# Two-layer graph network on one core: steps taken from the loop counter, whole-group one-hots, 36 dense strips

## The diff under test

The steps of layer 0 and of the last block now take the group from the loop counter as long as there are whole rounds of six groups (M = 624 groups), with the window's base read from a row in SBUF in each step; the last group and every further window of a group stand in a small table, worked off in extra rounds. The one-hot of a group is one DVE instruction that reads the targets and the negated base directly, and in the last block a second one multiplies the weights in; ACT's copies of offsets and weights are gone. In layer 0 ACT issues the loads of the 64 features, products have three buffers in place of two, and the layernorm output of a block of nodes is made one round earlier. The dense strips go from 40 to 36, with the groups of the four strips added to the gathered ones. Of the scatters of target scores 60 are issued beside z, and seven of the last block's scatters between its gathers.

```diff
+THALF = 3
+TRING = 2 * THALF
...
+SOON = 3
...
-DENSE_STRIPS = 40
-EARLY = 136
-MIDDLE = 24
-LATE = 205
+DENSE_STRIPS = 36
+EARLY = 148
+MIDDLE = 25
+LATE = 168
...
+    SURE = -(-DT // P) - 1
+    APART = 6
+    assert GC + SURE * APART <= n_groups
...
-    most_steps = n_groups + n_nodes // W
-    most_iter = -(-most_steps // RING)
...
-    step_cols = -(-(most_iter * RING + 2 * RING) // P)
+    M = n_groups // RING * RING
+    assert M % TRING == 0 and (M - G0) % TRING == 0
+    most_extra = n_groups - M + n_nodes // W
+    most_x = -(-most_extra // RING)
+    most_tx = -(-most_extra // TRING)
+    most_iter = M // RING + most_x
+    assert n_groups > M and x_blocks <= M // RING
+
+    x_room = max(x_blocks + 2 * CH, most_iter + 1)
+    step_cols = -(-(most_extra + 3 * TRING) // P)
     n_table = step_cols * P
...
+        neg_base = tensor(whole, "neg_base", [P, n_groups + n_table])
+        base_row = tensor(whole, "base_row", [1, n_groups], I32)
...
+        def extra_rounds(eng):
+            return eng.value_load(counts[0:1, 4:5], min_val=1, max_val=most_x)
+
+        def base_at(eng, g):
+            return eng.value_load(base_row[0:1, bass.ds(g, 1)], min_val=0, max_val=n_nodes - 1)
+
+        def entry_at(eng, s, least=0):
+            return eng.value_load(step_gb[0:1, bass.ds(s, 1)], min_val=least * 2 ** NODE_BITS,
+                                  max_val=last_g * 2 ** NODE_BITS + spare)
...
+        def jump_scatter(pool, b):
+
+            pool.indirect_dma_start(jump, bass.IndirectOffsetOnAxis(ap=jump_at[:, b:b + 1], axis=0),
+                                    q_node[:, 1, b:b + 1], None).then_inc(jumps_set, 16)
...
-                product = tensor(c, "product", [P, 2, TILES, K64])
-                minus_base = tensor(c, "minus_base", [P, n_table])
-                offs = tensor(c, "offs", [P, RING, TILES])
+                product = tensor(c, "product", [P, HALF, TILES, K64])
...
-                    with sp.Fori(0, n) as i:
-                        ahead = steps_from(mybir.EngineType.SP, i * RING + RING, RING)
+                        load(u, u)
+                    with sp.Fori(0, M // RING - 1) as i:
                         for u in range(RING):
 
                             sp.wait_ge(embedded, i * RING + (u + 1))
                             alone(sp)
-                            load(ahead[u], u)
-                            sp.wait_ge(product_set, i * RING + (u + 1))
+                            load(i * RING + (u + RING), u)
...
-                            pool.tensor_tensor(product[:, u % 2, :, :], edge_f[:, u, :, :], v_all, ALU.mult).then_inc(product_set, 1)
-
-                        pool.wait_ge(h0_set, i + 1)
-                        alone(pool)
-                        block_x = xn[:, bass.ds(i, 1), :].rearrange("p a d -> p (a d)")
-                        pool.tensor_tensor(block_x, block_x, h0[:, :], ALU.add).then_inc(h0_added, 1)
+                            pool.tensor_tensor(product[:, u % HALF, :, :], edge_f[:, u, :, :], v_all, ALU.mult).then_inc(product_set, 1)
+                            if u == 0:
+                                pool.wait_ge(h0_set, i + 1)
+                                alone(pool)
+                                block_x = xn[:, bass.ds(i, 1), :].rearrange("p a d -> p (a d)")
+                                pool.tensor_tensor(block_x, block_x, h0[:, :], ALU.add).then_inc(h0_added, 1)
...
-                        g = group_of(act, entry)
-                        act.activation(offs[:, u, :], dst_e[:, bass.ds(g * TILES, TILES)], ACT.Identity,
-                                       bias=minus_base[:, bass.ds(s, 1)]).then_inc(offset_set, 1)
-
-                    act.wait_ge(const0, 4)
-                    first = steps_from(mybir.EngineType.Activation, 0, RING)
+                    def next_h0(r):
+
+                        act.wait_ge(h0_added, r + 1)
+                        alone(act)
+                        act.activation(h0[:, :], xn[:, bass.ds(r + 1, 1), :].rearrange("p a d -> p (a d)"), ACT.Relu,
+                                       bias=shift0[:, bass.ds(r + 1, 1)], scale=rstd0[:, bass.ds(r + 1, 1)]).then_inc(h0_set, 1)
+
                     for u in range(RING):
-                        offset(first[u], u, u)
...
-                        ahead = steps_from(mybir.EngineType.Activation, i * RING + RING, RING)
+                    with act.Fori(0, M // RING - 1) as i:
                         for u in range(RING):
                             s = i * RING + u
 
                             act.wait_ge(summed, s + 1)
                             silu(s + 1, u + 1)
-                            act.wait_ge(hot_set, s + 1)
+                            act.wait_ge(product_set, s + 1)
                             alone(act)
-                            offset(ahead[u], i * RING + (u + RING), u)
-
-                        act.wait_ge(h0_added, i + 1)
-                        alone(act)
-                        act.activation(h0[:, :], xn[:, bass.ds(i, 1), :].rearrange("p a d -> p (a d)"), ACT.Relu,
-                                       bias=shift0[:, bass.ds(i, 1)], scale=rstd0[:, bass.ds(i, 1)]).then_inc(h0_set, 1)
...
+                    def one_hot(u, g, col):
+
+                        v.scalar_tensor_tensor(out=hot[:, u], in0=dst_e[:, bass.ds(g * TILES, TILES)].unsqueeze(2).to_broadcast([P, TILES, W]),
+                                               scalar=neg_base[:, bass.ds(col, 1)], in1=cols[:, :, :], op0=ALU.add,
+                                               op1=ALU.is_equal).then_inc(hot_set, 1)
...
+                    def finish(s, u, g, b):
+
+                        v.wait_ge(summed, s + 2)
+                        v.wait_ge(added, s + RING)
+                        v.tensor_tensor(acc[:, bass.ds(b, W)], acc[:, bass.ds(b, W)], ps_s[u][0:H + 1, 0:W],
+                                        ALU.add).then_inc(added, 1)
+                        v.wait_ge(product_set, s + 1)
+                        v.wait_ge(r_set, s + HALF)
+                        alone(v)
+                        v.tensor_reduce(r_e[:, bass.ds(g * TILES, TILES)], product[:, u % HALF, :, :], AX.X,
+                                        ALU.add).then_inc(r_set, 1)
...
-                    with v.Fori(0, n) as i:
-                        steps = steps_from(mybir.EngineType.DVE, i * RING, RING)
+                    with v.Fori(0, M // RING - 1) as i:
                         for u in range(RING):
                             s = i * RING + u
-
-                            one_hot(s + HALF, u + HALF)
-                            b = base_of(v, steps[u])
-
-                            v.wait_ge(summed, s + 2)
-                            v.wait_ge(added, s + RING)
-                            v.tensor_tensor(acc[:, bass.ds(b, W)], acc[:, bass.ds(b, W)], ps_s[u][0:H + 1, 0:W],
-                                            ALU.add).then_inc(added, 1)
-                            g = group_of(v, steps[u])
-                            v.wait_ge(product_set, s + 1)
-                            v.wait_ge(r_set, s + 2)
-                            alone(v)
-                            v.tensor_reduce(r_e[:, bass.ds(g * TILES, TILES)], product[:, u % 2, :, :], AX.X,
-                                            ALU.add).then_inc(r_set, 1)
+                            b = base_at(v, s)
+                            one_hot((u + HALF) % RING, i * RING + (u + HALF), i * RING + (u + HALF))
+                            finish(s, u, s, b)
...
                     pool.sem_inc(q_set, UNROLL)
-                    with pool.Fori(0, chunks // UNROLL) as i:
-                        for u in range(UNROLL):
-                            t = i * UNROLL + u
-
-                            pool.wait_ge(z_set, t + 3)
-                            alone(pool)
-                            pool.tensor_copy(q_node[:, :, bass.ds(t * CH, CH)],
-                                             z_out[:, u, :, D:Q].rearrange("p k q -> p q k")).then_inc(q_set, 1)
+                    for t in range(chunks):
+
+                        pool.wait_ge(z_set, t + 3)
+                        pool.tensor_copy(q_node[:, :, t * CH:(t + 1) * CH],
+                                         z_out[:, t % UNROLL, :, D:Q].rearrange("p k q -> p q k")).then_inc(q_set, 1)
+                        pool.wait_ge(q_set, t + (UNROLL + 1))
+                        for b in range(t * SOON, (t + 1) * SOON):
+                            jump_scatter(pool, b)
 
                 @block.scalar
                 def _(act):
...
                 def _(pool):
                     pool.iota(high_row[:, :], [[1, HI]], 0, 0, allow_small_or_imprecise_dtypes=True).then_inc(look_const, 1)
-                    for b in range(x_blocks):
-                        pool.indirect_dma_start(jump, bass.IndirectOffsetOnAxis(ap=jump_at[:, b:b + 1], axis=0),
-                                                q_node[:, 1, b:b + 1], None).then_inc(jumps_set, 16)
```

(125 more changed lines are left out.)

224 lines of the change are left out of this document (115 added, 109 removed).

## The program it belongs to

```python
dst = jnp.minimum((12500 * uniform(400000) ** 2.0).astype(int32), 99999)   # then sorted, src with it
...
h = relu(layernorm(x))
# layer 0: per edge silu(attr16 @ W_emb + b_emb) @ W_lin + b_lin, summed over the edges of a target
x = x + h + segment_sum(edge_emb, dst)
h = relu(layernorm(x))
# layer 1: attention
z_node = h @ Wn.T;  z_edge = edge_attr_64 @ We.T
logits = z_node[src] @ a_src + z_node[dst] @ a_dst + z_edge @ a_e
e = leaky_relu(logits, 0.2)
alpha = softmax of e over the edges of each target
x = x + h + segment_sum(alpha[:, None] * z_node[src], dst)
```

## Baseline

| what | value |
|---|---|
| median time of 3 runs | 4894.37 us (4890.46 to 4896.33) |
| the profiled execution's own time | 4899.31 us |
| its span | 4897.7 us |
| PE busy | 3577.7 us (73%) |
| DVE busy | 3589.6 us (73%) |
| ACT busy | 1103.7 us (23%) |
| POOL busy | 3012.3 us (62%) |
| granted PE clock, 245 to 1347 us (layer 0) | 0.98 |
| granted PE clock, 2730 to 4000 us (dense block) | 0.84 |
| granted PE clock, 4300 to 4700 us (last block) | 0.99 |

### Profiler output for the unedited kernel

The page is one execution under the profiler, slowest core; times in us unless marked ns, Lnnn a source line. Parts: engine busy times, 40 slices in busy tenths (PEclk is TensorE's granted clock), DMA queues, the critical chain, the costliest instruction groups (busy, mean ns, idle before and its releaser), DMA issues. The chain is left out here.

```text
span 4897.7 us, 134923 instructions
## 1 busy us (share of the span) xinstructions
PE 3577.7 (73%) x30741; PEld 3046.3 (62%) x30741; DVE 3589.6 (73%) x17012; ACT 1103.7 (23%) x3510; POOL 3012.3 (62%) x3121
## 2 busy tenths in 40 slices
PE   0077777777743777777761099999999996888887
PEld 0055555555543566666651089998988895766775
DVE  4466666566643999999988088888888885777776
ACT  0033333333332000000000022222222222333332
POOL 0065555555503777777778777777777777777210
PEclk9599999999957777766665578988898887999998
DMA  2244444444413477777771433333433335888767
GB/s 102 88 113 115 114 117 113 116 112 117 114 73 115 110 209 209 211 208 209 210 204 63 160 105 108 108 107 105 108 105 110 105 108 164 285 287 287 206 199 233
DMA packets 509945, 726.57 MB, mean 148 GB/s; under 512 B 100437, under 2 KB 362978, under 8 KB 508636
## 3 DMA queue, kind: packets, MB, share of 16 engines
q1 hardware_dynamic: 371292, 504.62, 32.8%
q0 software_dynamic: 79744, 161.60, 14.6%
q10 hardware_dynamic: 58774, 59.17, 3.5%
HBM read 553.76 MB, written 171.14 MB: 148 GB/s over the span
## 5 line engine op out<-in xcount | busy, mean ns | idle before, releaser
L954 POOL DMA_INDIRECT gath<-z_table,src_g x2125 | 2112.8, 994 | 659.2 <-issue 641.2
L1037 PE MATMUL ps_q<-q_part,low_hot 128*128 128x98 bf16 x9375 | 726.1, 249 | 287.5 <-DVE low_hot L1069 274.8
L1037 PEld LDWEIGHTS ps_q<-q_part,low_hot 128*128 128x128 bf16 x9375 | 610.9, 122 | 402.7 <-DVE low_hot L1069 402.7
L1448 PE MATMUL ps_a<-high_hot,low_hot 128*128 128x98 f32 x4608 | 817.9, 334 | 23.0 <-DVE high_hot L1491 7.4
L1077 DVE SCALAR_TENSOR_TENSOR picked<-high_row,high_e,ps_q 128x98 bf16<-128x98 f32 x3125 | 788.4, 312 | 24.9 <-PE ps_q L1037 1.8
L1448 PEld LDWEIGHTS ps_a<-high_hot,low_hot 128*128 128x128 f32 x4608 | 722.0, 230 | 118.5 <-issue 43.5
L577 POOL TENSOR_TENSOR product<-edge_f,v_edge 128x320 f32<-128x320 f32 x630 | 618.5, 1001 | 280.2 <-DVE r_e L690 270.4
L1491 DVE TENSOR_SCALAR high_hot<-count_row,digit_c,alpha_c 128x98 f32<-128x98 f32 x2304 | 785.0, 341 | 0.0
L1490 DVE TENSOR_SCALAR low_hot<-count_row,digit_c 128x128 f32<-128x128 f32 x2304 | 648.2, 281 | 130.8 <-PE ps_a L1448 64.4
L638 PEld LDWEIGHTS ps_s<-hot,hid 128*65 128x65 f32 x6300 | 474.5, 142 | 322.7 <-ACT hid L590 203.3
L1700 DVE TENSOR_SCALAR hot<-cols,offs,alpha_s 128x64 f32<-128x64 f32 x2145 | 523.3, 325 | 184.1 <-ACT alpha_s L1642 82.8
(11 more groups left out here) (304 smaller groups left out, 2660.6 us busy)
## 6 DMA issues: line engine op xcount, KB each, us to landing
rows<-stage SPq DMA_DIRECT2D x432, 320.0 KB
edge_f<-in_ea SPq DMA_DIRECT2D x636, 160.0 KB, 2.2
low_b<-lo_tab SPq DMA_DIRECT2D x625, 160.0 KB
stage<-gath SPq DMA_DIRECT2D x229, 320.0 KB
stage<-gath ACTq DMA_DIRECT2D x136, 320.0 KB
gath<-z_table,src_g POOLq DMA_INDIRECT x2125
ea<-in_ea SPq DMA_DIRECT2D x636, 40.0 KB, 1.8
stage<-gath POOLq DMA_DIRECT2D x60, 320.0 KB
```

The costliest lines, as they stand in the source:

```text
L954: pool.indirect_dma_start(rows[:, j, :], None, z_table, bass.IndirectOffsetOnAxis(ap=src_g[:, t:t + 1], axis=0)).then_inc(rows_in, 16)
L1037: ins = pe.matmul(ps_q[u][:, j * HI:(j + 1) * HI], low_hot[:, u, j * P:(j + 1) * P], q_part[:, k, :], start=(k == 0), stop=(k == 2))
L1448: pe.matmul(ps_a[k // QUAD % 4][:, at:at + HI], low_hot[:, k % HOTS, :], high_hot[:, k % HOTS, :], start=True, stop=True).then_inc(piece_d ...
```

## Forecast, written ahead of the run

TensorE was taken to bound the dense block and fill most of each step elsewhere, with waits as the rest. From 4894 us, dense block -140, layer 0 -70, last block +30, setup and softmax -2 gave 4712; predicted 4710, 4620 to 4800.

## Measured

Run time went down by 3.7%.

The kernel after takes 4711.64 us (median of 4 runs, 4710.01 to 4714.85), the kernel before 4895.35 us (4 runs): a ratio of 0.9625, 95% interval 0.9609 to 0.9642. The profiled execution spans 4708.4 us, against 4897.7 us before: 189.3 us less (the medians differ by 183.7 us).

What follows compares the result with a forecast made beforehand.

Steps and rivals of the forecast that it cites:

- Layer 0: First loop over edge groups: fewer waits for hid and ea cut the step from 1.78 to 1.67 us, 70 us less.
- Dense block: Large matmuls, bound by TensorE: 36 strips for 40 give 16 batches for 18, at 70 us each, 140 us less.
- 1.78 us a step, TensorE busy for 1.55 of it: Layer 0 before the change: 700/393 us a step, TensorE busy 1.55 us, the rest waiting for hid and ea.
- Last block: Final gather-and-sum block: 450 steps instead of 426 at 1.66 us, 747 us against 728; 30 us added.
- near 765 us: Last block: GpSimd's gathers, 655 us, and nine scatters following at about 10 us may end the block then.
- 104 groups at 6.3 us: Last block: GpSimd gathers 104 groups instead of 60, each five gathers of 0.95 us and 0.3 idle, 655 us.
- The setup: Start of the kernel: the smaller step table saves about 8 us.
- the strongest way to slower: Register loads and dynamic addresses hold VectorE: layer 0 +76, last block +149, ending near 4980 us; chance of slower 0.05.

## Looking back

### Why the prediction was right in its sum and wrong in three of its terms

The forecast was 4710 us, 4620 to 4800; measured were 4711.64 us. The direction and the total hold, but the total owes its closeness to luck: layer 0 gave 118 us more than its term, while the last block took 90 us and the stretch around z 40 us more than theirs.

Three stretches matter. Layer 0 is the first loop over the groups of edges, in rounds of six steps; the dense block is the run of large matmuls, in batches of 128 pieces; the last block gathers the other groups on GpSimd and sums them by windows. A read is the load of entries of the step table into registers of an engine's queue.

The main cause of the outcome is layer 0: it went from 1130 to 942 us, and this 188 us is the whole gain, since all else sums to -1 us. Its round of six steps was set by SyncE's queue: twelve transfers at 0.6 to 0.7 us and a read of six table entries within a pause of 3.0 to 3.6 us, and right behind it by ScalarE with the same read. With the read gone from SyncE alone layer 0 took 1043 us, with it gone from ScalarE too 981 us; with SyncE's transfers and read put back into the kernel after it took 1145 us. The last 39 us are not separated: they lie between VectorE's own read of six entries, ScalarE's offsets, the third product buffer, the layernorm output made one round early, and TensorE's granted clock, which was 0.95 with the two reads gone and 1.00 after the whole change.

- Dense block: 140 us were expected from 16 batches in place of 18. The trace has 4096 records for 4608, and its matmuls from first to last take 1134 us for 1279, 145 us less (with the loads ahead of them, which took 13 us more, the stretch lost 132 us). This term was right.
- Layer 0: 70 us were expected, 188 us came. The step "1.78 us a step, TensorE busy for 1.55 of it" failed: it added the busy times of two lines that overlap. From 500 to 1200 us they were 306.7 and 303.2 us, with 91.2 us of idle before each: 792 us in 700, which gave the overlap away. The stretch view counts the union: 838 us for 630 steps before, 1.33 us, and the step fell to 942/630 = 1.50 us, below the supposed floor. TensorE's waits for ea, the edge attributes that SyncE loads, were read rightly, but were put down to loads that queue behind the products; it was the length of SyncE's stream itself. And register loads were booked as a cost on VectorE alone, while the read that counted stood on SyncE and ScalarE. A lone read on VectorE is not the cheaper form: 0.305 + 0.19 us, six of them 3.0 us, against 2.2 us for six entries at once on SyncE. But SyncE's stopped the queue that set the round, and VectorE's are spread over the steps. VectorE's one-hot was taken at 0.54 us and took 0.80 us in the mean beside GpSimd, and VectorE is now busy for 820 of the 942 us.
- Last block: +30 us were expected, +120 us came. That GpSimd could end the block was seen, "near 765 us", but the sum took a value halfway between that and the steps. It ended the block 870 us after the block's first matmul. The term that was mis-sized is 104 groups at 6.3 us: they took 7.55 us. In the 6.3 us the stores were left out (about 0.6 us each); seven scatters stand between; and the gathers slowed from 0.951 to 1.054 us under the whole-group operations that were to help. With those undone gathers took 0.953 us and the kernel 4663.05 us, so this part of the change costs 49 us. That GpSimd's share of groups sets the end is shown by twelve groups moved to the dense block, where GpSimd had 84 us to spare: 4645.27 us.
- So the strips bring little by themselves: alone they take 18 us off the kernel before (4876.99 us), since what 16 batches save goes into more gathers on GpSimd in the last block; TensorE's loop ended 84 us before the block did.
- Around z, the node features of layer 1: nothing was put in the sum, without a reason given, and 39.8 us came on top. GpSimd now makes a copy and three scatters for each of 20 chunks:

```profile
1338.20 0.20 POOL L910 COPY q_node<-z_out 125x10 f32<-125x10 f32 x1
1338.70 1.20 POOL L533 DMA_INDIRECT jump<-q_node,jump_at  x1 [0.30 <-POOL q_node L910]
1340.21 1.19 POOL L533 DMA_INDIRECT jump<-q_node,jump_at  x1 [0.30 <-issue]
1341.70 1.18 POOL L533 DMA_INDIRECT jump<-q_node,jump_at  x1 [0.30 <-issue]
1342.88 0.21 POOL L910 COPY q_node<-z_out 125x10 f32<-125x10 f32 x1
```

That is 4.7 us a chunk. The matmuls of z, first to last, take 69 us for 51, and the last copy, which the lookup of the source scores needs, ends about 30 us after the last of them, where it ended 3 us after before. This is read from the trace; no run undid it. The setup, where 8 us were expected of the smaller table, gave 21 us.

What the forecast named as the strongest way to slower, VectorE held by a lone read in every step at 1.9 us a step in layer 0 and 1.95 in the last block, did not come: the step is 1.50 us in layer 0 and 650/381 = 1.71 us in the last block, where VectorE does sit idle for 204 us of 650 before its first operation but GpSimd is the later one.

### What to carry to other kernels

A queue that issues transfers has a length of its own: add up its issues and its register reads over a round before a wait for its data is taken for latency or for the wait in front of it. Where work is moved from one stretch to another, price each engine's whole list there (gathers, stores, scatters), because the one that ends last takes back the gain. Busy times of lines that overlap are no floor; the union in the stretch view is nearer to one.

### What the runs showed of the hardware that was not expected

A whole-group one-hot on VectorE (scalar_tensor_tensor, 128x320 f32) took 0.53 us where it began 0.16 us ahead of a product on GpSimd, and 1.25 us where the two began together. VectorE and then GpSimd in layer 0 of the kernel after, in order of time:

```profile
808.25 1.25 DVE L712 SCALAR_TENSOR_TENSOR hot<-dst_e,neg_base,cols 128x320 f32<-128x320 f32 x1
...
809.95 0.53 DVE L712 SCALAR_TENSOR_TENSOR hot<-dst_e,neg_base,cols 128x320 f32<-128x320 f32 x1
```

```profile
808.29 0.86 POOL L612 TENSOR_TENSOR product<-edge_f,v_edge 128x320 f32<-128x320 f32 x1 [0.96 <-DVE r_e L725]
810.11 3.10 POOL L612 TENSOR_TENSOR product<-edge_f,v_edge 128x320 f32<-128x320 f32 x3 [0.95 <-DVE r_e L725]
```

The first one-hot starts 0.04 us ahead of GpSimd's product and ends 0.35 us after it; the second has a start of 0.16 us and keeps its 0.53 us. Of the 471 one-hots from 450 to 1150 us, the 245 that started while a GpSimd operation ran took 1.02 us in the mean, the 226 others 0.55 us. The older tensor_tensor of the same size took 0.48 us in the median of the kernel before without GpSimd at work and 0.62 us beside it, at most 0.63 us. The Trainium skill, SBUF — State Buffer, "SBUF: two separate sides", says that VectorE and GpSimd share one port pair as an exclusive lock, which a VectorE operation with two inputs in SBUF needs against a GpSimd operation that reads SBUF. The trace agrees for the new operation (0.53 against 1.25 us) and not for the older one, which has two such inputs too and lost 0.14 us; there the measurement decides. The same section says that GpSimd cannot write the descriptors of its transfers while VectorE runs an operation in a two-port mode. Whether these operations run in one, no row shows; the rows show that the gathers took 1.054 us beside them against 0.953 us with the operations by tile, a tenth more.

A lone register read took 0.305 us on VectorE at the median (its TENSOR_LOAD), 1.27 us for six on SyncE. The Trainium skill, DMA: Bandwidth & Descriptors, "Latency and other measured facts", gives a floor of about 600 ns for a tensor_load, without saying from which memory; the 298 ns of the shortest here, from a row in SBUF, is below it, and the measurement decides.

TensorE's granted clock fell in two of the faster kernels. In layer 0 it was 0.98 in the kernel before, 0.93 with SyncE's read taken away, 0.95 with ScalarE's taken away too, and 1.00 in the kernel after. In the two in the middle TensorE stopped once a round for 1.6 or 2.2 us, where in the kernel before no stop from 500 to 1200 us was over 1.9 us; behind one of 2.21 us the pair of matmuls that took 0.76 us took 1.38 us.
